# The linear attention's output projection in three float32r products, its last group behind the next chunk's keys; weights split in place; the router in four products

### What does this kernel compute?

```python
    x = x + _L0_attn_a_ref(_layernorm(x, axis=-1), wq, wk, wv, wo)
    x = x + _L0_ffn_ref(_layernorm(x, axis=-1), router_w, router_b, expert_w, expert_b, out_w, out_b)
    x = x + _L0_attn_b_ref(_layernorm(x, axis=-1), Wq, bq, Wk, bk, Wv, bv, Wo, bo)
    x = x + _L0_ffn_ref(_layernorm(x, axis=-1), router_w, router_b, expert_w, expert_b, out_w, out_b)
...
    # linear attention, per chunk; q, k with rope in full form
                scores = jnp.einsum('bhid,bhjd->bhij', qi, ki) * diag[None]
                o_intra = jnp.einsum('bhij,bhje->bhie', scores, vi)
                o_inter = jnp.einsum('bhid,bhde->bhie', qi * q_dec[None, :, :, None], kv)
                kv = blk[None, :, None, None] * kv + jnp.einsum('bhjd,bhje->bhde', ki * k_dec[None, :, :, None], vi)
...
        return jnp.einsum('bse,de->bsd', o, wo)
...
    # mixture
        router_logits = jnp.einsum('bsh,he->bse', x, router_w) + router_b
...
        expert_out = jax.nn.gelu(jnp.einsum('bsh,ehd->ebsd', x, expert_w) + expert_b[:, None, None, :])
        combined = jnp.einsum('bse,ebsd->bsd', gates, expert_out)
        return jnp.einsum('bsd,df->bsf', combined, out_w) + out_b
```

### What does the change do?

- The outputs `oT` and the weights `wo` are kept in two float32r parts. ScalarE rounds, VectorE subtracts to get the low part, and `y` takes three products a head. `wo` is split in the first chunk.
- The last group of `y` moves behind the next chunk's keys and values, and the mixture's projection behind its keys. VectorE's two residuals and the mixture's norm statistics move with them.
- The raw copies of the weights lie where their low parts will, so they are overwritten in place; the load of `wo` waits for nothing.
- The decay table (1 MB) is no longer loaded. It is formed from a causal mask and the reciprocal of the query decay, in four operations a group instead of one. The cosine table is half as wide.
- The router's high and low weights lie side by side, so that one product takes both: four products instead of six. The logits are then added in two operations instead of one.

```diff
         expert_high = sb("expert_high", [P, KD, E * D], F32R)
+        with nc.sbuf_tensor("expert_raw", [P, KD, E * D], F32) as expert_raw:
+            pass
         expert_low = sb("expert_low", [P, KD, E * D], F32R)
-        router_high = sb("router_high", [P, KD, E], F32R)
-        router_low = sb("router_low", [P, KD, E], F32R)
+        router_parts = sb("router_parts", [P, KD, 2 * E], F32R)
...
+        wo_high = early("wo_high", [P, H, D], F32R)
+        with nc.sbuf_tensor("wo_raw", [P, H, D], F32) as wo_raw:
             pass
-        wo_sb = early("wo_sb", [P, H, D], F32)
-        cosa_sb = early("cosa_sb", [P, NC, DH], F32)
+        wo_low = early("wo_low", [P, H, D], F32R)
+        cosa_sb = early("cosa_sb", [P, NC, DH // 2], F32)
         sina_sb = early("sina_sb", [P, NC, DH], F32)
         qdec_sb = early("qdec_sb", [P, H], F32)
         vdec_sb = early("vdec_sb", [P, H], F32)
-        intra_sb = early("intra_sb", [P, H * P], F32)
+        idec_sb = early("idec_sb", [P, H], F32)
+        causal = early("causal", [P, P], F32)
...
-        oT = early("oT", [P, H, P], F32)
+        oT_high = early("oT_high", [P, OUTS, GR, P], F32R)
+        oT_low = early("oT_low", [P, OUTS, GR, P], F32R)
...
-            (decay_loaded, [(qdec_sb[:], q_decay), (vdec_sb[:], v_decay), (intra_sb[:], intra)]),
-            (rest_loaded, [(xs[:, 1:NC, :], x_rows[:, 1:NC, :]), (cosa_sb[:, 1:NC, :], cos_a[:, 1:NC, :]),
+            (decay_loaded, [(qdec_sb[:], q_decay), (vdec_sb[:], v_decay)]),
...
-            (wo_loaded, [(wo_sb[:], woT)]),
+            (wo_loaded, [(wo_raw[:], woT)]),
...
             for signal, group in loads:
-                if signal is wo_loaded:
-
-                    sp.wait_ge(w_split, 2 + HKV)
                 for dst, src in group:
...
+            pool.memset(causal[:], 1.0).then_inc(causal_ready, 1)
+            pool.wait_ge(causal_ready, 1)
+            pool.affine_select(causal[:], causal[:], [[1, P]], ALU.is_ge, 0.0, base=0, channel_multiplier=-1).then_inc(causal_ready, 1)
...
             def copy_outputs(n, g):
 
                 act.wait_ge(attended, HKV * n + g + 1)
-                wait(act, lin_out, n)
-                act.copy(oT[:, g * GR:(g + 1) * GR, :].rearrange("p h t -> p (h t)"),
-                         bank[O_BANK[g]][:]).then_inc(oT_ready, 1)
+                group = HKV * n + g
+                wait(act, y_added, group - OUTS + 1)
+                act.copy(oT_high[:, group % OUTS].rearrange("p h t -> p (h t)"), bank[O_BANK[g]][:]).then_inc(oT_rounded, 1)
+
+            def round_outputs_weights():
+                act.wait_ge(wo_loaded, all_loaded[wo_loaded])
+                for g in range(HKV):
+                    heads = slice(g * GR, (g + 1) * GR)
+                    act.copy(wo_high[:, heads, :], wo_raw[:, heads, :]).then_inc(wo_rounded, 1)
...
+                    round_outputs_weights()
+                if moe is not None:
+                    gelu(moe, 3)
+                if lin is not None:
+                    copy_outputs(lin, 3)
+                if is_known(lin, 0):
                     round_experts()
-                if moe is not None:
-                    gelu(moe, 3)
-                if lin is not None:
-                    copy_outputs(lin, 3)
                 if moe is not None:
                     copy_mixed(moe, bank[5][:, 0:D])
...
-            def keys_values(n):
+            def keys(n):
                 pe.wait_ge(LA.s_xnT, n + 1)
                 if is_known(n, 0):
                     pe.wait_ge(w_split, 1)
                 ps = take("k", n)
                 project_parts(ps[:], LA, wkv_high[:, :, 0:W], wkv_low[:, :, 0:W]).then_inc(k_projected, 1)
+
+            def values(n):
...
                 if g0 == 0:
-                    at_first(pe, n, wo_loaded)
                     take("y", n)
-                pe.wait_ge(oT_ready, HKV * n + g1)
-                for h in range(g0 * GR, g1 * GR):
-                    last = pe.matmul(bank[LIN["y"]][:, 0:D], oT[:, h, :], wo_sb[:, h, :], start=(h == 0), stop=(h == H - 1))
-                if g1 == HKV:
-                    last.then_inc(lin_out, 1)
+                for g in range(g0, g1):
+                    if is_known(n, 0):
+                        pe.wait_ge(wo_split, g + 1)
+                    pe.wait_ge(oT_ready, HKV * n + g + 1)
+                    slot = (HKV * n + g) % OUTS
+                    for h in range(GR):
+                        head = g * GR + h
+                        y = bank[LIN["y"]][:, 0:D]
+                        pe.matmul(y, oT_high[:, slot, h, :], wo_high[:, head, :], start=(head == 0), stop=False)
+                        pe.matmul(y, oT_high[:, slot, h, :], wo_low[:, head, :], start=False, stop=False)
+                        last = pe.matmul(y, oT_low[:, slot, h, :], wo_high[:, head, :], start=False, stop=(head == H - 1))
+                    last.then_inc(y_added, 1)
...
-                project_parts(logits_at, LF, router_high, router_low).then_inc(logit_done, 1)
+                for k in range(KD):
+                    pe.matmul(logits_at, LF.xnT[:, k, :], router_parts[:, k, :], start=(k == 0), stop=False)
+                    last = pe.matmul(logits_at[:, 0:E], LF.xnT_low[:, k, :], router_parts[:, k, 0:E], start=False, stop=(k == KD - 1))
+                last.then_inc(logit_done, 1)
...
-                    keys_values(lin)
+                    keys(lin)
+                if moe:
+                    moe_project(moe - 1, bank[6][:, 0:D])
+                if lin is not None:
+                    values(lin)
+                    if lin:
+                        lin_project(lin - 1, 3, 4)
                     queries(lin, 0)
                     queries(lin, 1)
                     turn_keys(lin)
...
                     turn_mixed(moe, bank[5])
-                if lin is not None:
-                    lin_project(lin, 3, 4)
-                if moe is not None:
-                    moe_project(moe, bank[6][:, 0:D])
 
             linear_chunks(pe, step1)
+            moe_project(EARLY - 1, bank[6][:, 0:D])
+            lin_project(LAST, 3, 4)
...
-                cs = cosa_sb[:, n, :].unsqueeze(1).broadcast_to([P, GR, DH])
+                cs = cosa_sb[:, n, :].unsqueeze(1).unsqueeze(1).broadcast_to([P, GR, 2, DH // 2])
                 sn = sina_sb[:, n, :].rearrange("p (t e) -> p t e", t=2).unsqueeze(1).broadcast_to([P, GR, 2, DH // 2])
                 dve.tensor_tensor(s_buf.rearrange("p (h t e) -> p h t e", t=2, e=DH // 2), swapped(view), sn, ALU.mult)
-                dve.tensor_tensor(c_buf.rearrange("p (h e) -> p h e", e=DH), view, cs, ALU.mult).then_inc(done, 1)
+                dve.tensor_tensor(c_buf.rearrange("p (h t e) -> p h t e", t=2, e=DH // 2),
+                                  ps[:].rearrange("p (h t e) -> p h t e", t=2, e=DH // 2), cs, ALU.mult).then_inc(done, 1)
...
             def weigh(n, g):
 
                 if g == 0:
                     at_first(dve, n, decay_loaded)
+                    if is_known(n, 0):
+                        dve.wait_ge(causal_ready, 2)
+                        dve.reciprocal(idec_sb[:], qdec_sb[:]).then_inc(idec_ready, 1)
+                        dve.wait_ge(idec_ready, 1)
                 dve.wait_ge(scored, HKV * n + g + 1)
                 wait(dve, attended, HKV * n + max(g - 1, 0))
-                dve.tensor_tensor(prob[:, g % 2, :], bank[LIN[f"S{g}"]][:], intra_sb[:, g * W:(g + 1) * W],
-                                  ALU.mult).then_inc(prob_ready, 1)
+                for h in range(GR):
+                    cols = slice(h * P, (h + 1) * P)
+                    last = dve.scalar_tensor_tensor(
+                        out=prob[:, g % 2, cols], in0=causal[:], scalar=idec_sb[:, g * GR + h:g * GR + h + 1],
+                        in1=bank[LIN[f"S{g}"]][:, cols], op0=ALU.mult, op1=ALU.mult)
+                last.then_inc(prob_ready, 1)
...
+            def split_outputs(n, g):
+                group = HKV * n + g
+                dve.wait_ge(oT_rounded, group + 1)
+                dve.tensor_tensor(oT_low[:, group % OUTS].rearrange("p h t -> p (h t)"), bank[O_BANK[g]][:],
+                                  oT_high[:, group % OUTS].bitcast(F32).rearrange("p h t -> p (h t)"),
+                                  ALU.subtract).then_inc(oT_ready, 1)
+
+            def split_output_weights():
+                for g in range(HKV):
+                    dve.wait_ge(wo_rounded, g + 1)
+                    heads = slice(g * GR, (g + 1) * GR)
+                    dve.tensor_tensor(wo_low[:, heads, :], wo_raw[:, heads, :], wo_high[:, heads, :].bitcast(F32),
+                                      ALU.subtract).then_inc(wo_split, 1)
...
-                dve.tensor_tensor(logits[:], logits_at, router_bias[:], ALU.add).then_inc(logit_read, 1)
+                dve.tensor_tensor(logits[:], logits_at[:, 0:E], router_bias[:], ALU.add).then_inc(logit_high, 1)
+                dve.wait_ge(logit_high, n + 1)
```

(114 more changed lines are left out.)

### What did one profiled run look like?

The page is one execution under the profiler, slowest core; times in us unless marked ns, Lnnn a source line. Parts: engine busy times, 40 slices in busy tenths (PEclk is TensorE's granted clock), DMA queues, the critical chain, the costliest instruction groups (busy, mean ns, idle before and its releaser), DMA issues.

```text
span 595.1 us, 9333 instructions
## 1 busy us (share of the span) xinstructions
PE 545.8 (92%) x3064; PEld 368.1 (62%) x3064; DVE 378.3 (64%) x842; ACT 281.9 (47%) x532; POOL 228.0 (38%) x367
## 2 busy tenths in 40 slices
PE   4789999999999999999999699999889899999995
PEld 2457677686777776867767466555444334568873
DVE  4666556646555465466443577886978757359886
ACT  4553514414334235143132376676446575875553
POOL 1715407216245063172260785433113023135562
PEclk9999999999999999999999899999979989999997
DMA  8930000000000000000021000000000000000000
GB/s 258 406 145 1 1 0 2 0 1 1 2 1 0 1 1 2 1 1 2 0 64 61 19 1 2 2 2 4 2 2 3 2 2 2 2 1 11 18 19 26
DMA packets 8143, 15.90 MB, mean 27 GB/s; under 512 B 1568, under 2 KB 5280, under 8 KB 7584
## 3 DMA queue, kind: packets, MB, share of 16 engines
q1 hardware_dynamic: 8096, 15.31, 7.2%
HBM read 14.12 MB, written 1.05 MB: 25 GB/s over the span
## 4 chain that ended last, share of the span: by engine, by line
PE 67%; DVE 9%; POOL 6%; issue 6%; ACT 4%; DMA 4%; SPq 4%; DVEq 0%; POOLq 0%; ACTq 0%
PE banks L1045 9%; PE banks L951 7%; PE banks L953 7%; PE banks L952 7%; PE banks L1032 5%; PE banks L1015 5%; PE banks L1034 4%; PE banks L1023 4%; PE banks L945 4%; PE banks L1243 4%; DVE max_part L1561 3%; PE banks L1223 3%; PE banks L1007 2%; PE banks L1199 2%; ACT exps L884 2%
## 5 line engine op out<-in xcount | busy, mean ns | idle before, releaser
L1561 DVE TENSOR_REDUCE max_part<-banks 128x2 f32<-128x256 f32 (+2 forms) x96 | 86.7, 952 | 20.7 <-PE banks L1209 13.7
L884 ACT ACTIVATE exps<-banks 128x1024 f32<-128x1024 f32 (+1 forms) x80 | 71.6, 941 | 28.9 <-PE banks L1223 26.5
L778 ACT ACTIVATE gelus<-biased 128x512 f32<-128x512 f32 x64 | 40.1, 630 | 55.6 <-DVE biased L1417 48.9
L1045 PE MATMUL banks<-wo_sb,oT 128*128 128x256 f32 x256 | 59.0, 379 | 0.0
L571 POOL TENSOR_TENSOR q_rot<-rot_c,rot_s 128x512 f32<-128x512 f32 x32 | 43.2, 1351 | 31.0 <-DVE rot_c L1327 29.8
L951 PE MATMUL banks<-expert_high,moe_xnT 128*128 128x512 f32 x128 | 54.9, 429 | 0.0
L1417 DVE TENSOR_TENSOR biased<-banks,expert_bias 128x512 f32<-128x512 f32 x64 | 43.0, 683 | 17.1 <-PE banks L953 14.4
L1045 PEld LDWEIGHTS banks<-wo_sb,oT 128*128 128x128 f32 x256 | 47.6, 190 | 9.7 <-issue 4.3
L666 POOL TENSOR_SCALAR_AFFINE_SELECT exps<-exps 128x256 f32<-128x256 f32 (+1 forms) x48 | 23.3, 492 | 76.2 <-ACT exps L884 76.2
L1380 DVE SCALAR_TENSOR_TENSOR state<-state,banks 128x128 f32<-128x128 f32 x112 | 24.6, 281 | 41.1 <-PE banks L1034 38.8
L953 PE MATMUL banks<-expert_high,moe_xnT_low 128*128 128x512 f32 x128 | 50.4, 394 | 0.0
(11 more groups left out here) (159 smaller groups left out, 1182.8 us busy)
## 6 DMA issues: line engine op xcount, KB each, us to landing
wq_raw<-in_wqT SPq DMA_DIRECT2D x4, 512.0 KB, 8.4
expert_raw<-in_expert_w SPq DMA_DIRECT2D x1, 2048.0 KB, 13.4
wo_sb<-in_woT SPq DMA_DIRECT2D x1, 2048.0 KB, 17.9
wkv_raw<-in_wkvT SPq DMA_DIRECT2D x2, 512.0 KB, 5.4
intra_sb<-in_intra SPq DMA_DIRECT2D x1, 1024.0 KB, 9.0
expert_bias<-in_expert_b SPq DMA_DIRECT2D x1, 1024.0 KB, 13.9
qT_all<-maxT SPq DMA_DIRECT2D x64, 2.0 KB
out<-xs SPq DMA_DIRECT2D x8, 128.0 KB, 1.7
```

The lines of the kernel that those rows point to most:

```text
L884: act.activation(exps[:, i % EXPS, :, 0:n * len(pairs)], home("score_exp", i)[:, :, 0:n * len(pairs)], ACT.Exp).then_inc(exp_done, 1)
L1045: last = pe.matmul(bank[LIN["y"]][:, 0:D], oT[:, h, :], wo_sb[:, h, :], start=(h == 0), stop=(h == H - 1))
L1561: last = dve.tensor_reduce(max_part[:, u, :, k, t % TILES], scores[:, :, at:at + n], AX.X, ALU.max)
```

### What were the times without the change?

| what | value |
|---|---|
| time, median of 3 (lowest, highest) | 599.39 us (599.36, 602.27) |
| the profiled execution's own time | 596.81 us |
| its span | 595.1 us |
| PE busy (share) | 545.8 us (92%) |
| DVE busy (share) | 378.3 us (64%) |
| ACT busy (share) | 281.9 us (47%) |
| POOL busy (share) | 228.0 us (38%) |
| PE busy from 60 to 300 us, the full steps | 98% |
| chain that ended last: PE, DVE, POOL, ACT | 67%, 9%, 6%, 4% of the span |
| one router product of 128x8, from its start to the next one's | 0.11 us |
| granted TensorE clock, mean | 0.983 |

### Faster or slower?

Run time went up by 1.2%.

The changed kernel takes 607.34 us (604.52 to 609.92) against 599.62 us of the kernel before on the same chip: a ratio of 1.0115, 95% interval 1.0072 to 1.0159. By the ratio it is slower by about 7 us (4.3 to 9.5); the two medians are 7.7 us apart. The profiled execution has a span of 606.5 us at a mean granted clock of 0.969; before it was 595.1 us at 0.983.

The account below looks back on a forecast made before the run. TensorE, busy 98% of the time in the full steps, was taken to set the pace there. With 13 us gone and 11.5 us back, the kernel would end about 1.5 to 2 us earlier: 597.5 us, between 589 and 606.

Parts of the forecast that it names:

- the start: First chunk: rounding and splitting wo, with the experts' split sliding into the next chunk's keys, costs 4 us.
- the decay table's load: First queries: without the decay table they no longer wait for its load, about 1.2 us gone.
- The slide of the experts' split: First chunk: the experts' split moves into the next chunk's keys, priced together with the split of wo at 4 us.
- The products: Output projection: three float32r products over 256 columns take 0.37 us a head instead of 0.43, about 8 us gone.
- The strongest way to the other side: Three 256-column products save nothing, each held to its weight load; the time is about 606 us; no chance of its own.
- Two short waits a step hidden, 2.5 us: Full steps: moving the last group and the mixture's projection hides two short waits, about 0.4 us a step.
- the router: Linear phase: two router products fewer at 0.11 us remove 1.5 us; later the extra logits addition takes the rest back.
- The keys late on GpSimd: Each step: GpSimd computes the mixture's deviation before adding the keys, which come some 0.7 us late, 5 us in all.
- The weighing: TensorE's path about once a step: weighing in four operations takes 0.88 instead of 0.69 us, 1.5 us in all.
- The last residual of the linear attention: End of the linear attention: the last residual comes 1 us later.

### Why was the prediction wrong?

The prediction said 597.5 us, between 589 and 606, from a sum of 13 us gone and 11.5 us come back. The kernel took 607.3 us, 1.15% more than before (0.7% to 1.6%). The main cause is the first chunk: from the first transposition of keys to the second it takes 42.4 us instead of 35.05, 7.4 us more, and that is as much as the whole slowdown. The largest part of it is the split of `wo`: with this split alone taken away (and `wo` left out of the result) the stretch fell to 37.6 us and the kernel to 601.99 us. The steps behind it, one a chunk and about 40 us each, were to earn this back and gained only 0.1 us each. Measured against the forecast, the start is 4.6 us worse, and seven steps at 0.6 us less gain each are about 4 us worse.

**The start: the step that failed most.** The prediction gave it 4 us, for the split of `wo` and for the experts' own split that slides into the next chunk's keys, and took 1.2 us off for the decay table's load: 2.8 us. It measured 7.4. It named both splits, but not that VectorE would reach that of `wo` only at 42.03 us, behind the last weighing and a split of the outputs, though ScalarE had rounded the first quarter a good 3 us earlier. The parts, read from the two traces: TensorE gets to `y` 1.2 us later, mainly because the weighings before it are longer; it waits 3.0 us for the split; its first 18 products run 0.21 instead of 0.12 us apart, at 1.2 GHz, about 1.6 us; that `y` itself is cheaper gives back 1.2 us; and from there to the second chunk's keys 2.8 us of waits are new. That sums to 7.4. Of the 2.8 us, 1.5 are the wait for the keys that GpSimd adds late, as in each later step. The slide of the experts' split alone is not shown to cost anything: with the keys added before the deviation TensorE did not wait for them, and with all three causes taken off the stretch took 34.8 us, less than before the change, the experts' split standing before the keys both times. In the changed kernel it can hold at most 0.6 us of the wait for the keys, 1.5 less the 0.9 of a step without any split, and some of the shorter waits.

**The lower clock behind the wait: not foreseen.** TensorE's granted clock was 1.00 up to 43 us, through nearly all of the wait of 3.0 us that ended at 43.35 us, and 0.57 from 43 to 47 us; that is, it was at its lower level of 1.2 GHz for most of them. The Trainium skill (TensorE: Matmul & The Clock Gate, "What's actually happening") describes a gate that takes the clock to half after an idle stretch; the trace agrees in the level, with products of 256 columns 0.21 us apart instead of 0.12. The profiles differ in whether it falls: in all three kernels profiled with the wait of 3.0 us it fell, and behind a wait of 2.56 us, with the weighing in one operation, it stayed up. So a wait puts this at risk, and whether its 1.6 us come in each execution is not shown.

**The products: right.** A float32r product over 256 columns was expected at 0.12 us and comes every 0.118. A head of `y` costs 0.35 instead of 0.43 us, 1.3 us a step; forecast were 8 us over the eight chunks, 1 us a step. The strongest way to the other side, that such products save nothing, was not what happened, although the time it gave, 606 us, is near the measured one.

**"Two short waits a step hidden, 2.5 us": wrong.** The prediction let the moved group of `y` and the moved projection hide them. There was only one of 0.2 us, at the switch from the mixture's projection to the keys. In the changed kernel this switch comes in the middle of keys and values and costs the same, and a gap of 0.3 us stands before the keys. Nothing was hidden, and about 0.3 us a step were added. This agrees with the kernel without the split of `wo`, the late keys and the weighing in four operations: its step is 39.27 us, 1.1 below the 40.40 of before, where 1.3 for `y` and 0.2 for the router would give 1.5.

**The keys late on GpSimd: right, 0.6 of 0.7 us a step.** The mixture's statistics come behind the moved group of `y` and GpSimd takes the deviation first, so TensorE waits 0.9 us for the keys in each step. With the keys added first the step fell from 40.31 to 39.71 us. With the whole move undone it fell to 39.57 us, so the move had nothing to pay for its cost.

**The weighing: right in place, too small.** The weighing of the scores in four operations was priced at 0.88 us, from the four operations on the state; four operations on the scores take 1.12 us instead of 0.69 for one. TensorE waits 0.61 us for them at the third group instead of 0.17, in each step. With the weighing put back into one operation (the decay left out of it) the step fell by 0.45 us and TensorE reached `y` in the first chunk 1.3 us earlier. The prediction had 0.2 us a step.

**The decay table's load: right in kind, 0.3 us and not 1.2.** Without the load GpSimd starts the first queries at 17.26 us instead of 18.29. But its second operation on them takes 1.90 us instead of 1.04, beside a VectorE that splits weights, and the first transposition of queries starts at 21.51 us instead of 21.80.

**The steps as a whole.** Expected was a gain of 0.7 us a step, measured 0.1: 1.5 us saved, and 0.6 net for the keys and queries, 0.45 for the weighing and 0.3 for the new order come back. With the split of `wo`, the late keys and the weighing in four operations off at once the kernel took 594.26 us, a ratio of 0.991 (0.987 to 0.995): the saving is real, and the waits it brought were larger. The last residual of the linear attention was expected 1 us later and came 0.5 us later, counted from the last keys.

**Left open.** How much the router's four products do for the later layers was not tried alone. The profiled executions differ by 4.1 us behind the linear attention, but also in the clock there, and the executions at one clock leave no room for a loss of that size. Why the clock fell more often there in one profile than in the other stays open; executions of one kernel differ in it too. The split of `wo` at another place in VectorE's program was not tried either, though the trace has one: VectorE stood idle for 2.08 us before the last weighing, from about 38.3 us on, and the first rounded quarter of `wo` was there at 38.4 us. An estimate from the durations: its split of 1.16 us would fit, and `y` could start at once. How much of the 3.0 us would go is not shown, as the later quarters would still come behind the weighing.

### What carries over to other kernels?

A product in more parts moves work to the engines that make the parts. Price the making at the place in their program where it will stand, first of all in the first pass, when the weights are made and every engine is behind; sort it before whatever waits for it, into an idle stretch of the engine that makes it. Older work that it pushes out of a hiding place has to be checked at its new place: here the experts' split looked guilty, and the wait behind it was gone when another engine's order was changed. An operation moved behind a neighbour hides nothing if the trace shows no idle time at its old place, and what depends on it (here the statistics, the deviation and the keys, in the order of GpSimd's program) is then late in every step.

### What was not expected of the hardware?

VectorE's normalization of the mixture's input (L1349, 128x256) takes 1067 ns instead of 405 in all seven steps. In the sixth it starts at 260.33 us while GpSimd adds the keys, from 259.98 to 261.25, and ends at 261.40, 0.15 us behind that. With the keys added earlier it takes 404 ns again. The changed kernel, then the one with the keys first:

```profile
L1349 DVE TENSOR_SCALAR moe_xn<-xs,moe_mv,moe_rstd x7: 1067/1067/1290, 58.6 to 300.6; 128x256 f32<-128x256 f32 x7
```

```profile
L1350 DVE TENSOR_SCALAR moe_xn<-xs,moe_mv,moe_rstd x7: 404/404/404, 60.5 to 298.4; 128x256 f32<-128x256 f32 x7
```

The Trainium skill (SBUF — State Buffer, "SBUF: two separate sides") says that VectorE, when its operation is in a mode that uses both ports or has two inputs in SBUF, and GpSimd share a port pair that one of them holds for a whole instruction while the other blocks. These lines agree in that VectorE was held up until GpSimd's operation was nearly over. They differ in the rest: fully blocked, VectorE would have had its 0.40 us still to go when GpSimd ended, and 0.15 us were measured. GpSimd's operation of 1.90 us in the first chunk would fit it too, but was not tried alone.
